# Maxima in front of the weighings, and preparation for later groups moved into later slots

**Trace summary.** The page is one execution under the profiler, slowest core; times in us unless marked ns, Lnnn a source line. Parts: engine busy times, 40 slices in busy tenths (PEclk is TensorE's granted clock), DMA queues, the critical chain, the costliest instruction groups (busy, mean ns, idle before and its releaser), DMA issues.

```text
span 947.5 us, 11963 instructions
## 1 busy us (share of the span) xinstructions
PE 923.3 (97%) x4416; PEld 671.4 (71%) x4416; DVE 614.8 (65%) x757; ACT 354.8 (37%) x577; POOL 313.1 (33%) x241
## 2 busy tenths in 40 slices
PE   4989899999999999999999999999999999999998
PEld 3655455655665566567888888888888888888886
DVE  6765777677767777877767555644765365557437
ACT  3335555555555555663322312213212213122120
POOL 4446777787778777882100000000000000000000
PEclk9979999999999999999999999999999999999999
DMA  6522423352336236701302101002010002010012
GB/s 255 115 64 67 112 68 90 89 157 68 90 90 156 68 90 178 223 4 42 111 1 71 64 1 44 1 1 78 12 45 1 0 24 66 1 45 23 23 44 89
DMA packets 27304, 65.66 MB, mean 69 GB/s; under 512 B 4720, under 2 KB 4976, under 8 KB 25456
## 3 DMA queue, kind: packets, MB, share of 16 engines
q1 hardware_dynamic: 26592, 64.25, 24.1%
q10 hardware_dynamic: 656, 0.66, 0.2%
HBM read 32.25 MB, written 7.34 MB: 42 GB/s over the span
## 4 chain that ended last, share of the span: by engine, by line
PE 93%; DVE 5%; ACT 1%; DMA 1%; issue 0%; POOL 0%; DVEq 0%; POOLq 0%
PE bank L385 16%; PE bank L386 15%; PE bank L387 15%; PE max_banks L385 9%; PE max_banks L386 9%; PE max_banks L387 9%; PE bank L508 7%; PE bank L540 6%; PE max_banks L522 3%; DVE neg_max L1073 2%; PE max_banks L554 1%; PE bank L488 1%; PE bank L496 1%; PE max_banks L496 1%; DMA lora_raw<-lora_in 1%
## 5 line engine op out<-in xcount | busy, mean ns | idle before, releaser
L942 ACT ACTIVATE probs<-bank 128x512 f32<-128x512 f32 x256 | 152.2, 596 | 115.0 <-PE bank L508 114.6
L801 POOL TENSOR_TENSOR p_sum<-p_sum,probs 128x512 f32<-128x512 f32 x128 | 175.0, 1392 | 13.8 <-ACT probs L942 12.7
L1073 DVE TENSOR_REDUCE neg_max<-max_banks 128x4 f32<-128x2048 f32 x64 | 146.6, 2291 | 34.7 <-PE max_banks L522 34.0
L801 POOL TENSOR_TENSOR p_sum<-probs 128x512 f32<-128x512 f32 x64 | 84.3, 1347 | 82.3 <-PE max_banks L554 72.0
L508 PE MATMUL bank<-stack 97*128 97x512 f32 x256 | 110.6, 433 | 0.1
L1251 DVE TENSOR_TENSOR h<-max_banks,silu 128x512 f32<-128x512 f32 x30 | 20.7, 691 | 92.4 <-PE max_banks L387 92.3
L818 ACT ACTIVATE hT_hi<-h 128x2048 fp32r<-128x2048 f32 x15 | 28.8, 1917 | 133.7 <-PE bank L387 85.1
L385 PE MATMUL bank<-xn2T_hi,gu_hi 128*128 128x512 f32 x192 | 74.8, 390 | 0.0
L385 PE MATMUL max_banks<-xn2T_hi,gu_hi 128*128 128x512 f32 x192 | 74.8, 390 | 0.0
L387 PE MATMUL max_banks<-xn2T_hi,gu_lo 128*128 128x512 f32 x192 | 74.7, 389 | 0.0
L387 PE MATMUL bank<-xn2T_hi,gu_lo 128*128 128x512 f32 x192 | 74.7, 389 | 0.0
(11 more groups left out here) (173 smaller groups left out, 1955.3 us busy)
## 6 DMA issues: line engine op xcount, KB each, us to landing
stack<-qk_parts SPq DMA_DIRECT2D x192, 128.0 KB, 2.4
gu_raw<-w_gu_in SPq DMA_DIRECT2D x16, 512.0 KB, 3.6
x_in<-x_in SPq DMA_DIRECT2D x8, 512.0 KB, 5.3
x_res<-x_in SPq DMA_DIRECT2D x16, 256.0 KB, 3.0
dn_raw<-w_down_in SPq DMA_DIRECT2D x4, 1024.0 KB, 4.9
x_dram<-x_res SPq DMA_DIRECT2D x12, 256.0 KB, 2.4
x_in<-x_dram SPq DMA_DIRECT2D x6, 512.0 KB, 8.6
y<-x_dram SPq DMA_DIRECT2D x3, 1024.0 KB, 7.5
```

The lines of the kernel that those rows point to most:

```text
L801: nc.gpsimd.tensor_tensor(p_sum[:, j, :], a, probs[:, kt % 2, j, :], ALU.add)\
L942: nc.scalar.activation(probs[:, kt % 2, j, :], ps_s[u % 2][:], ACT.Exp, scale=SCALE)\
L1073: nc.vector.tensor_reduce(neg_max[:, n % 2, t:UNITS:TT], max_banks[:], AX.X, ALU.max, negate=True)\
```

**Old kernel.**

- median of 3 runs: 947.76 us (944.48 to 948.05)
- profiled execution: 949.43 us, span 947.5 us
- TensorE busy: 923.3 us, 97%
- VectorE busy: 614.8 us, 65%
- ScalarE busy: 354.8 us, 37%
- GpSimd busy: 313.1 us, 33%
- chain that ended last: PE 93%, DVE 5%, ACT 1%, DMA 1%

**Task.**

```
def lora_linear(x, W, b, Bm, Am):
    return x @ W.T + b + 0.5 * (x @ Bm.T) @ Am.T          # rank 16
n = layernorm(x)
q, k, v = (split_heads(lora_linear(n, W, b, B, A)) for q, k, v)
attn = softmax(q @ k.T * 32**-0.5)
x = x + lora_linear(merge_heads(attn @ v), Wo, bo, Bo, Ao)
n = layernorm(x)
h = silu(n @ w_gate) * (n @ w_up)                          # 2048 wide
x = x + keep_2_largest_of_4(h) @ w_down
```

**Modification.** In the loop over units the maxima stand ahead of the weighing and the sums. The statistics of the second batch's layer norm move in group 0 from units 2 and 3 to units 9 to 11, and its normalisation from group 0 to group 1. The output weight's adapter (matmuls, VectorE's addition) moves from ahead of group 0 into group 1, units 3 and 15; its high part (ScalarE) into groups 1 and 2; its low part from GpSimd ahead of group 0 to VectorE in group 2. Sixteen matmuls of the identity are put ahead of the first adapter matmuls. In group 2 the first maxima go from unit 0 to unit 2.

```diff
-BN0_AT, AGGR0_AT, NORMALISE0_AT = {2: (0, 1), 3: (2, 3)}, 3, {7: (0,), 10: (1,), 11: (2,), 14: (3,)}
+BN0_AT, AGGR0_AT, NORMALISE0_AT = {9: (0, 1), 10: (2, 3)}, 11, {1: 0, 3: 1, 5: 2, 7: 3}
+O_WEIGHT_LO_AT = (3, 5, 7, 11)
+LORA_O_UNIT = 3
+LORA_O_AT = {LORA_O_UNIT: (0, 1), 15: (2, 3)}
+WARM_UP = 16
...
-    return (0 if n else 2, 6, 9 if n % GROUPS == 1 else 8, 13 if n == 1 else 12)
+    return (2 if n in (0, 2) else 0, 6, 9 if n % GROUPS == 1 else 8, 13 if n == 1 else 12)
...
-        lora_hi = sb("lora_hi", 168, [2, D], F32R)
+        lora_hi = sb("lora_hi", 152, [2, D], F32R)
...
-        ps_lora = [... (0, 1, 0, 1), (0, 1, 0, 1))]
+        ps_lora = [... (0, 1, 0, 1), (3, 4, 3, 4))]
...
+            pe.wait_ge(consts_ready, 3)
+            for _ in range(WARM_UP):
+                nc.tensor.matmul(banks[6][:, 0:P], ident[:], ident[:], start=True, stop=True)
...
             maxima(0, 2)
-            for c in range(2):
-                lora_vo(3, c)
             pe.wait_ge(w_lo_done[2], KT)
...
             transpose_max(0)
-            for c in range(2, KT):
-                lora_vo(3, c)
-
-            pe.wait_ge(lora_done[3], KT)
             maxima(1, 0)
+
+            pe.wait_ge(lora_done[2], KT)
...
                     scores(n, u)
-                    if u % GH == 0 and (n or u):
-                        weigh(*((n, u // GH - 1) if u else (n - 1, KK - 1)))
-                    if u == SUM_UNIT and n:
-
-                        sums(n - 1)
                     if u in max_units(n):
...
+                            if n == 2 or n == 1 and u > LORA_O_UNIT:
+
+                                pe.wait_ge(lora_done[3], 2 * n)
                             maxima(ahead, t)
+                    if u % GH == 0 and (n or u):
+                        weigh(*((n, u // GH - 1) if u else (n - 1, KK - 1)))
+                    if u == SUM_UNIT and n:
+
+                        sums(n - 1)
...
+                    if n == 1 and u in LORA_O_AT:
+                        pe.wait_ge(m_done, TT * 2 + 2 if u < UNITS // 2 else TT * 3 + 1)
+                        for c in LORA_O_AT[u]:
+                            lora_vo(3, c)
...
-            weight_lo(3)
...
-                    if n == 0 and kt == 2:
+                    if n == 0 and kt == KK - 1:
                         inverse_deviation(1)
...
-            weight_hi(3, 0)
-            weight_hi(3, 1)
             keep_v(1)
...
-            weight_hi(3, 2)
-            weight_hi(3, 3)
...
+                    if n == 1 and u in (5, 6):
+                        weight_hi(3, u - 5)
+                    if n == 2 and u in (2, 3):
+                        weight_hi(3, u)
...
+            def weight_o_lo(c):
+                dve.wait_ge(w_hi_done[3], c + 1)
+                nc.vector.tensor_tensor(w_lo[3][:, c], w_raw[3][:, c], w_hi[3][:, c].bitcast(F32), ALU.subtract)\
+                    .then_inc(w_lo_done[3], 1)
...
-            add_lora(3, 0)
-            add_lora(3, 1)
             reduce(0, 3)
-            add_lora(3, 2)
-            add_lora(3, 3)
             reduce(1, 0)
...
+                    if UNITS * n + u - 1 - UNITS in LORA_O_AT:
+                        for c in LORA_O_AT[UNITS * n + u - 1 - UNITS]:
+                            add_lora(3, c)
+                    if n == 2 and u in O_WEIGHT_LO_AT:
+                        weight_o_lo(O_WEIGHT_LO_AT.index(u))
...
-                    if n == 0:
-                        for t in NORMALISE0_AT.get(u, ()):
-                            normalise(1, t)
+                    if n == 1 and u in NORMALISE0_AT:
+                        normalise(1, NORMALISE0_AT[u])
```

More of the change, by code:

```diff
@@ L195, in block_kernel @@
         ps_maxT, ps_ln, ps_sum = ps_m[0], (ps_m[0], ps_m[1], ps_m[2], ps_m[1]), ps_m[3]
-        ps_lora = [[banks[i] for i in of] for of in ((0, 2, 0, 2), (1, 3, 4, 5), (0, 1, 0, 1), (0, 1, 0, 1))]
+        ps_lora = [[banks[i] for i in of] for of in ((0, 2, 0, 2), (1, 3, 4, 5), (0, 1, 0, 1), (3, 4, 3, 4))]
         ps_ln0 = (banks[4], banks[5], banks[7], banks[6])
@@ L566, in lora_vo @@
                     pe.wait_ge(lora_done[m], c - 1)
-                elif m == 3:
-                    pe.wait_ge(lora_done[2], c + 3)
                 for term in range(3):
                     lora(m, c, term)
+            pe.wait_ge(consts_ready, 3)
+            for _ in range(WARM_UP):
+                nc.tensor.matmul(banks[6][:, 0:P], ident[:], ident[:], start=True, stop=True)
             pe.wait_ge(lora_lo_done, 1)
```

**Estimate beforehand.** The prediction took TensorE, busy in 97% of the span, to bound the kernel. Its terms, -7.3 + 2.8 + 1 + 8, came to 4.5 us more, 952 us, range 942 to 959 us.

**After the run.** Run time went up by 1.6%.

The changed kernel took 962.95 us in the median (962.34 to 964.45, 4 runs) against 947.9 us before (944.48 to 948.38, 4 runs). The ratio is 1.0162, 95% interval 1.0143 to 1.0181: 15 us slower, and above the range of 942 to 959 us that was given. The profiled execution took 962.34 us, its span 960.5 us.

What follows compares the result with a forecast made beforehand.

Steps and rivals of the forecast that it cites:

- the early gain: First group and the stretch before the first scores: a 2.85 us wait, clock loss and 1.5 us go, about 7.3 us less.
- The wait for row_max: Unit 12, thirteen groups: maxima put in front wait 0.6 us, perhaps 0.75 us, for row_max; 8 to 9 us added.
- nothing else hung on the order: Units other than 12: the order gains nothing, since the weighings there have no wait to lose.
- The adapter in group 1: Second group: the twelve returning adapter matmuls add about 0.23 us each, 2.8 us.
- waits together with the statistics: Statistics at units 9 to 11 delay unit 12's split of k; last adapter blocks wait for a reduction: 1 us together.

**Why the prediction was wrong.**

The main cause of the slowdown is the wait of the maxima for ScalarE's row_max at unit 12, 8.4 us of the 15 us. The changed kernel took 962.95 us against 947.9 us; with the weighing put back in front of the maxima at unit 12 alone it took 954.52 us, and the order alone, put into the kernel before, took 958.64 us against 948.51 us for the kernel before, run beside it. In the trace TensorE's matmuls start in the order of the program. At unit 12 the maxima need the bank that ScalarE empties, and ScalarE comes to that only after evacuating a projection. The weighing needed nothing that was late, so in front it hid the wait, and behind the maxima it is held up with them (maxima at 244.37 us after a wait of 0.58 us, weighing at 244.81 us): 8.4 us in 13 waits of up to 0.67 us. Two pieces of moved preparation cost most of the rest, and the early gain made up for a part.

Point by point:

- *The wait for row_max, forecast at 8 to 9 us.* This held: 8.4 us came back when unit 12 was put right, and the order alone cost 10.1 us by the medians, 8.3 us of it in these waits. That nothing else hung on the order, since the weighings at other units had no wait to lose, was not quite so: the trace before has one of 0.55 us for v and one of 0.70 us for probs.
- *The early gain, forecast at 7.3 us and counted in full.* The mechanism held, the size did not last. VectorE's statistics no longer stand ahead of the split of q, and the 2.85 us wait is gone. At the transpose of maxima in group 0, unit 11, the changed kernel is 8.5 us ahead (64.75 against 73.22 us). But the statistics moved alone gave 3.7 us (944.57 against 948.29 us), where the wait and the lower clock behind it had been put at nearly 6 us. The step treated a recovered clock as kept; in that run's profile the granted clock fell in the next stretch instead, 0.89 over 80 to 110 us, which had been at 1.00.
- *The adapter in group 1, forecast at 2.8 us for twelve matmuls, and 1 us for waits together with the statistics.* Here the sum failed. The second half alone, six matmuls, cost 5.6 us: without it the kernel took 957.36 us. The wait for a reduction, 1.29 us in the trace, was seen; what was not priced is what follows it, six matmuls at 0.43 us in place of 0.23 us and a weighing of 1.94 us in place of 1.06 us.
- *The low part of the output weight, moved from GpSimd to VectorE.* It was left out of the sum. One of its four pieces stood at unit 7 of group 2 between a reduction and the split of q that TensorE's next projection waits for: 2.17 us of wait, then matmuls at half clock for 6 us. With the last two pieces moved to later units the kernel took 958.02 us, 4.9 us less. The statistics in group 0 were the same pattern, VectorE work ahead of a split, and the prediction read it there and did not look for it in the slots that the change filled.

Two steps of the sum therefore failed. The first is the price of the added work in groups 1 and 2. For the adapter's second half the forecast had 1.4 us of matmuls and some of the 1 us, for the low part nothing; measured singly they cost 5.6 and 4.9 us. Clock losses were counted where the change removed a wait and not where it made one. The second is the early gain of 7.3 us, counted as kept. With all three costs out together (the weighing first again at unit 12, the two low-part pieces later, the adapter's second half left out) the forecast's other terms would leave the kernel 5 to 6 us faster than before (an estimate: 7.3 less 1.4 us for the adapter's first half and at most 1 us of waits). It was level, 947.24 against 948.29 us.

The single costs do not add: 962.95 less 947.24 is 15.7 us, not the 18.9 us that the single runs sum to. The profile of the run with all three out shows what may be one reason, a fall of the clock in group 1 behind another wait of 1.30 us. What else took the early lead is open, and so is what the sixteen matmuls of the identity do, which the forecast counted at nothing and no run took out: the granted clock over 10 to 24 us was 0.76 with them and 0.97 before.

A 512-column matmul follows the one before it after 0.43 us where the granted clock is 0.50 (97 to 103 us of the changed kernel) and after 0.23 us where it is 1.00 (105 to 110 us); these are its two levels, 1.2 and 2.4 GHz. The Trainium skill, page "TensorE: Matmul & The Clock Gate", section "Wait — 56ns, not 53.3ns?", gives 426.7 ns and 215.7 ns from start to start at 512 columns. The trace agrees on the first and is a little above the second.

**What to carry to other kernels.**

Where an instruction that waits holds up what stands behind it, as on TensorE here, one with a late input belongs behind work that is ready: before two neighbours are exchanged, read for each what it waits for and when that ends, and count the repetitions. Work moved off one path is put into some other queue; look in that queue for what the bounding engine waits for next, since a piece of about a microsecond ahead of it cost nearly 5 us here. Price a new wait of the matmul engine with the slower clock that may follow it, in the same way as a wait that is taken away.

**What the runs showed of the hardware.**

The waits of 0.58 to 0.67 us for row_max did not lower TensorE's clock where they stand among projections and scores: from 140 to 520 us of the changed kernel the granted clock is 1.00. In group 1, where scores, transposes and several waits alternate, it fell in some executions and not in others. From unit 1 of that group on, the kernel before and the one with the order alone have that group's matmuls in the same order. Behind the transpose of maxima, after a wait of 1.29 us in the first and 1.30 us in the second, the weighing took 1.07 us in the first and 1.93 us in the second. What decides between the two is not shown.

One kernel's runs differ along with the clock. Of ten runs of the kernel with the statistics moved alone, the three with a mean granted clock of 1.000 took 942.72 to 943.20 us; one with 0.989 took 948.38 us. A gain of half a per cent has to be read through this.

One and the same VectorE instruction varied in length. The normalising of o took 0.69 us at the least and 1.75 us at 115.38 us of the changed kernel, while GpSimd was in its sums:

```profile
114.88 3.37 POOL L809 TENSOR_TENSOR p_sum<-p_sum,probs 128x512 f32<-128x512 f32 x2
```

The Trainium skill, page "SBUF — State Buffer", section "SBUF: two separate sides", says that VectorE and GpSimd share one pair of ports as an exclusive lock, which a VectorE instruction with two inputs in SBUF takes against a GpSimd instruction that reads there, so that one waits for the other to end. The 1.75 us are in keeping with it, and so is a low-part piece that started at 120.57 us, before a sum at 120.63 us, and took 0.68 us; no run here took GpSimd's sums away to show it.
